# Rows moved to the experts in drained bursts, later values prepared in the loop, extra matmuls in the last routing

### What is the reference?

```python
# block 0, xt is layernorm(x); block 3 is alike, with silu(g) * u in place of gelu
gates = softmax(xt @ gate_w)                      # (2048, 8)
top_v, top_i = top_k(gates, 2); top_v /= sum(top_v)
h  = gelu(einsum('nd,edf->enf', xt, fc_w))        # f = 512
eo = einsum('enf,efd->end', h, proj_w)            # back to 128
x  = x + sum(top_v * eo of the two experts chosen)
# block 1 and block 3 attention need V = ctx @ Wv + bv, from the context alone
x  = x + attention(layernorm(x), ctx, ...)
```

### Which lines change?

The 32 moves of a layer are cut into seven groups by token tile (5, 1, 1, 1, 2, 2 and 4 tiles, two moves each) in place of four. In layer 0 GpSimd starts groups 1, 4 and 6 only when the group before has landed, which makes bursts of 10, 6, 8 and 8 moves, and the pauses between single moves are gone there; in layer 1 it waits after the first ten, and the last four tiles are moved between the first four puts. Slots get nine kinds in place of six, and the loads wait for the group that the next slots need. The counts of the first half are evaluated after the scaling of the second half's rows. The values for block 3 (`values(1)`) and the shares of the second half are evaluated inside the slot loop in place of before it, and TensorE no longer waits for those values. In layer 1 TensorE does 16, 9, 9 and 10 matmuls with ones in the routing, and 10 in place of 14 ahead of the loop. The key rows are stored at slot 16 in place of slot 8.

```diff
--- before.py
+++ after.py
@@ -34,25 +34,25 @@
 SLOTS = (TILES * P * TOPK + PARTIAL) // P
-SOON = 6
-SOON_ONLY = -(-(SOON * P * TOPK - PARTIAL) // P)
-FIRST_ONLY = -(-(GT * P * TOPK - PARTIAL) // P)
-THREE_ONLY = -(-(GT * P * TOPK * 3 // 2 - PARTIAL) // P)
+MOVED = (0, 5, 6, 7, 8, 10, 12, TILES)
+BURSTS = ((1, 4, 6), (1,))
+FILLED = [-(-(tiles * P * TOPK - PARTIAL) // P) for tiles in MOVED[1:-1]]
 FIRST_DONE = (GT * P * TOPK * 3 // 2 + PARTIAL) // P
-KINDS = 6
-
-COUNTED = ((SOON - 1, GT - SOON), (GT // 2 - 1, GT // 2))
+KINDS = 9
+
+COUNTS = 4
+COUNTED = ((4, 1), (1, 2))
 SPARE = 8
 USED = TILES * TOPK
 SEGMENTS = KINDS * E
 RING = 4
 YRING = 2 * RING
 STEPS = SLOTS - 3
-MOVES = TOPK * GT
 PAUSE = 192
 PACED = 3 * YRING
-WARM = 14
+WARM = 10
+LATER_VALUES = (2, 3, 4, 5)
 FIRST_M = (1, 2, 6, 7)
 LATE_AT = 5
@@ -81,7 +81,7 @@
 ROUNDS = STEPS // RING
 YROUNDS = STEPS // YRING
-ROWS_AT = 2 * RING
+ROWS_AT = 4 * RING
 EPS = 1e-5
 FILL = -float(2 ** 100)
 ROUND = 1.5 * 2.0 ** 23
...
@@ -425,6 +425,16 @@
         def y_slot(layer, t):
             return (Y if layer or t // YRING % 2 == 0 else YA)[:, t % YRING, :]
+        def landed(layer, group):
+
+            def moves(groups):
+                return sum(TOPK * (MOVED[i + 1] - MOVED[i]) for i in groups if i % RING == group % RING)
+            return 16 * (layer * moves(range(len(MOVED) - 1)) + moves(range(group + 1)))
+
+        def values_at(i, b):
+            at = (b + GB) % B if i else b
+            return bank[3 - i][:, at * P:(at + 1) * P]
+
         def turned_at(i):
             half = bank[4 + i % 2][:, 0:F2 // 2] if i < LAST else bank[6][:, i % 2 * F2 // 2:(i % 2 + 1) * F2 // 2]
             return half.bitcast(BF16)
@@ -492,14 +502,11 @@
                 if layer:
                     sp.wait_ge(dest_ready, base)
-                sp.wait_ge(scattered[0], 16 * TOPK * SOON * (layer + 1))
+                sp.wait_ge(scattered[0], landed(layer, 0))
                 for t in range(SLOTS):
-                    if t == SOON_ONLY:
-                        sp.wait_ge(scattered[1], 16 * TOPK * (GT - SOON) * (layer + 1))
-                    if t == FIRST_ONLY:
-                        sp.wait_ge(scattered[2], 16 * (MOVES // 2) * (layer + 1))
-                    if t == THREE_ONLY:
-                        sp.wait_ge(scattered[3], 16 * (MOVES // 2) * (layer + 1))
+                    if t in FILLED:
+                        group = FILLED.index(t) + 1
+                        sp.wait_ge(scattered[group % RING], landed(layer, group))
                     if t >= RING:
                         sp.wait_ge(dest_ready, base + t - RING + 1)
                     load(t)
@@ -671,10 +678,10 @@
             def scatter(layer, group, tile, choice):
                 pool.wait_ge(const_ready, 3)
-                pool.wait_ge(routed, GROUPS * layer + (2 if group > 1 else 1))
+                pool.wait_ge(routed, GROUPS * layer + (2 if tile >= GT else 1))
                 pool.indirect_dma_start(
                     out=xw_dram, out_offset=bass.IndirectOffsetOnAxis(ap=slot_i[:, choice, tile:tile + 1], axis=0),
-                    in_=XW[:, tile, :], in_offset=None).then_inc(scattered[group], 16)
+                    in_=XW[:, tile, :], in_offset=None).then_inc(scattered[group % RING], 16)
             def put(layer, t):
@@ -701,30 +708,29 @@
                 if layer == 0:
                     pool.wait_ge(pads_out, 16 * ((E * TILES + SPARE) // RING))
                 pool.wait_ge(routed, GROUPS * layer + 1)
-                for tile in range(GT):
+                last = len(MOVED) - 2
+                for tile in range(MOVED[1]):
                     for choice in range(TOPK):
-                        scatter(layer, 0 if tile < SOON else 1, tile, choice)
-                pool.wait_ge(scattered[0], 16 * TOPK * SOON * (layer + 1))
-                if layer == 0:
-                    pause()
-                else:
-                    pool.wait_ge(ex_xc, SLOTS + 1)
-                pool.wait_ge(routed, GROUPS * layer + 2)
-                for tile in range(GT, GT + GT // 2):
-                    for choice in range(TOPK):
-                        scatter(layer, 2, tile, choice)
-                        pause()
-                if layer == 0:
-                    for tile in range(GT + GT // 2, TILES):
+                        scatter(layer, 0, tile, choice)
+                for group in range(1, last + (layer == 0)):
+                    if group in BURSTS[layer]:
+                        pool.wait_ge(scattered[(group - 1) % RING], landed(layer, group - 1))
+                    if group >= RING:
+                        pool.wait_ge(scattered[group % RING], landed(layer, group - RING))
+                    if layer and group == RING - 1:
+                        pool.wait_ge(ex_xc, SLOTS + 1)
+                    for tile in range(MOVED[group], MOVED[group + 1]):
                         for choice in range(TOPK):
-                            scatter(layer, 3, tile, choice)
-                            pause()
+                            if layer and group >= RING - 1:
+                                pause()
+                            scatter(layer, group, tile, choice)
+                pool.wait_ge(scattered[last % RING], landed(layer, last - RING))
                 for t in range(SLOTS):
                     put(layer, t)
-                    if layer and t < GT // 2:
+                    if layer and t < TILES - MOVED[last]:
                         for choice in range(TOPK):
                             pause()
-                            scatter(layer, 3, GT + GT // 2 + t, choice)
+                            scatter(layer, last, MOVED[last] + t, choice)
                     if t < PACED:
                         pause()
...
@@ -1182,14 +1187,15 @@
                 dve.wait_ge(r_read, 1)
                 split3([rparts[:, i, :] for i in range(PARTS)], rrow).then_inc(r_evac, 1)
-            def values(i):
+            def values(i, batches=range(B)):
                 dve.wait_ge(setup_mm, B + 5 if i else 3)
-                for b in range(B):
-                    v = bank[3 - 3 * i][:, b * P:(b + 1) * P].rearrange("p (c h d) -> p c h d", c=HC, h=HPC)
+                for b in batches:
+                    v = values_at(i, b).rearrange("p (c h d) -> p c h d", c=HC, h=HPC)
                     dve.tensor_tensor(VB[:, b, :, 0:HPC * DK].rearrange("p c (h d) -> p c h d", h=HPC), v,
                                       chunk_mask[:, :].unsqueeze(1).unsqueeze(3).broadcast_to([P, HC, HPC, DK]), ALU.mult)
                     ins = dve.tensor_copy(VB[:, b, :, HPC * DK:VW], chunk_mask[:, :].unsqueeze(1).broadcast_to([P, HC, HPC]))
-                ins.then_inc(setup_evac, 1)
+                if B - 1 in batches:
+                    ins.then_inc(setup_evac, 1)
             def quantise(p):
...
@@ -1335,29 +1341,28 @@
                         table_out(layer)
                     link(dve.tensor_reduce(slot_f[:, k, :], pick[:, :, :], AX.X, ALU.add))
                 dve.tensor_copy(slot_i[:, :, half_tiles], slot_f[:, :, :]).then_inc(routed, 1)
-                if g == 0:
-                    first_counts(count)
+                return count
             FLOOR = -0.5 + 0.5 / P
             CEIL = (P - 1) / P - 0.5 + 0.5 / P
             def first_counts(count):
-                link(dve.tensor_copy(c68[:, :, :], count))
+                link(dve.tensor_copy(c5678[:, :, :], count))
                 dve.tensor_tensor(home2[:, :], c8, home[:, :], ALU.add)
-                dve.tensor_scalar(ends[:, 1:3, :], c68[:, :, :], 1.0 / P, FLOOR, ALU.mult, ALU.add)
+                dve.tensor_scalar(ends[:, 1:5, :], c5678[:, :, :], 1.0 / P, FLOOR, ALU.mult, ALU.add)
                 link(dve.tensor_scalar(ce8[:, :], c8, 1.0 / P, CEIL, ALU.mult, ALU.add))
-                dve.tensor_scalar(ends[:, 1:3, :], ends[:, 1:3, :], ROUND, -ROUND, ALU.add, ALU.add)
+                dve.tensor_scalar(ends[:, 1:5, :], ends[:, 1:5, :], ROUND, -ROUND, ALU.add, ALU.add)
                 link(dve.tensor_scalar(ce8[:, :], ce8[:, :], ROUND, -ROUND, ALU.add, ALU.add))
...
@@ -1414,10 +1419,11 @@
             def router(layer, g):
                 choices(layer, g)
-                places(layer, g)
+                count = places(layer, g)
                 if g == 0:
                     dve.wait_ge(rstd_ready, 3 * layer + 2)
                     ln_scaled(half(1))
+                    first_counts(count)
                     shares(layer, g)
             def experts(layer, ups):
@@ -1453,13 +1459,8 @@
                 dve.wait_ge(in_experts[layer], 16 * (len(ups) + 1) * E)
                 for t in range(RING):
                     weights(t)
-                if layer == 0:
-                    values(1)
-                shares(layer, 1)
                 destinations(0)
                 done_counts(layer)
-                if layer == 0:
-                    split_row()
                 for t in range(SLOTS):
```

(46 more changed lines are left out.)

### What did one profiled run look like?

One profiled execution on the slowest core, in us unless ns is written; L12 is line 12 of the kernel. 1 busy time (PEld: TensorE's weight loads), 2 busy tenths in 40 slices (PEclk: granted clock), 3 DMA queues, 4 the chain that ended last, 5 costly groups with the idle time before them and its releaser, 6 DMA issues.

```text
span 610.2 us, 12226 instructions
## 1 busy us (share of the span) xinstructions
PE 532.3 (87%) x3768; PEld 457.4 (75%) x3769; DVE 408.0 (67%) x1452; ACT 240.0 (39%) x551; POOL 273.1 (45%) x505
## 2 busy tenths in 40 slices
PE   4999990699998699999999978999995499999992
PEld 2678750699997499888987856766784189999992
DVE  8888852233447995466678868878787765655573
ACT  3455510355554444434443223355550043333330
POOL 3464378666657306910000010445625768774332
PEclk9999855599999899989998989999996599999997
DMA  9998012122252300000000350002100132211234
GB/s 293 378 329 262 17 53 66 49 71 69 70 141 97 106 1 1 2 0 1 1 2 0 119 158 1 2 1 91 50 0 19 57 71 64 65 56 53 78 108 122
DMA packets 48152, 47.65 MB, mean 78 GB/s; under 512 B 6470, under 2 KB 37603, under 8 KB 47942
## 3 DMA queue, kind: packets, MB, share of 16 engines
q1 hardware_dynamic: 43558, 37.68, 21.0%
q0 software_dynamic: 4544, 9.38, 4.7%
HBM read 27.53 MB, written 19.51 MB: 77 GB/s over the span
## 4 chain that ended last, share of the span: by engine, by line
PE 73%; DVE 18%; issue 3%; another core or an unknown queue 3%; ACT 1%; DMA 1%; DVEq 0%; POOL 0%; POOLq 0%; SPq 0%; ACTq 0%
PE bank L2396 16%; PE bank L2407 10%; PE bank L1981 8%; PE bank L2177 4%; PE bank L2222 4%; PE bank L2261 4%; PE bank L2250 2%; PE bank L1970 2%; PE bank L1971 2%; PE bank L1972 2%; PE bank L2384 1%; PE bank L2319 1%; DVE stats L1101 1%; PE bank L2212 1%
## 5 line engine op out<-in xcount | busy, mean ns | idle before, releaser
L2396 PE MATMUL bank<-xT,wcur 128*128 128x128 f32 x936 | 120.6, 280 | 3.9 <-ACT xT L883 3.7
L2396 PEld LDWEIGHTS bank<-xT,wcur 128*128 128x128 f32 x936 | 113.6, 196 | 4.9 <-ACT xT L883 4.3
L691 POOL DMA_INDIRECT yt<-Y,dest_i x62 | 61.6, 994 | 57.8 <-ACT Y L899 34.7
L634 POOL TENSOR_SCALAR var_eps<-mv 128x4 f32<-128x4 f32 (+2 forms) x12 | 2.9, 238 | 184.6 <-DVEq L1807 97.4
L675 POOL DMA_INDIRECT xw<-XW,slot_i x64 | 63.2, 987 | 26.2 <-issue 16.3
L967 ACT ACTIVATE hT<-bank,b_cols 128x512 f32<-128x512 f32 x64 | 43.9, 688 | 63.7 <-PE bank L1972 63.2
L1434 DVE COPY wcur<-WA 128x512 f32 x78 | 38.1, 490 | 43.6 <-PE bank L2396 40.1
L1981 PE MATMUL bank<-WC,hT 128*128 128x128 f32 x512 | 64.8, 282 | 0.0
L1981 PEld LDWEIGHTS bank<-WC,hT 128*128 128x128 f32 x512 | 62.3, 197 | 1.4
L1577 DVE SCALAR_TENSOR_TENSOR X<-bank,G,X 128x128 f32<-128x128 f32 x128 | 36.0, 343 | 32.9 <-PE bank L1981 28.3
L1449 DVE TENSOR_TENSOR hT<-gb,bank 128x512 f32<-128x512 f32 x39 | 26.8, 687 | 40.1 <-ACT gb L888 36.9
(11 more groups left out here) (405 smaller groups left out, 1169.5 us busy)
## 6 DMA issues: line engine op xcount, KB each, us to landing
xw<-pad_rows SPq DMA_DIRECT2D x34, 260.0 KB, 4.6
xrow<-xw SPq DMA_DIRECT2D x78, 65.0 KB
WA<-in_fc_dram SPq DMA_DIRECT2D x16, 256.0 KB, 4.9
YT<-yt SPq DMA_DIRECT2D x16, 256.0 KB, 3.6
WA<-in_pj_dram SPq DMA_DIRECT2D x8, 256.0 KB, 5.6
WB<-in_fc_dram SPq DMA_DIRECT2D x8, 256.0 KB, 4.4
WB<-in_pj_dram SPq DMA_DIRECT2D x8, 256.0 KB, 6.2
X<-in_x_dram SPq DMA_DIRECT2D x2, 512.0 KB, 4.4
```

The lines of the kernel that those rows point to most:

```text
L691: pool.indirect_dma_start(out=yt_dram, out_offset=bass.IndirectOffsetOnAxis(ap=dest_i[:, t:t + 1], axis=0), in_=y_slot(layer, t), in_offse ...
L2396: ins = pe.matmul(dst, wcur[:, s4, at:at + P], xT[s4 % 2][:, :], start=True, stop=True)
```

### How long did it take before?

| what | before |
|---|---|
| median of 3 runs | 612.52 us (612.04 to 613.9) |
| profiled execution, its own time | 612.42 us |
| span of the profiled execution | 610.2 us |
| mean granted TensorE clock | 0.924 |
| TensorE busy | 532.3 us, 87% |
| VectorE busy | 408.0 us, 67% |
| GpSimd busy | 273.1 us, 45% |
| ScalarE busy | 240.0 us, 39% |
| 64 moves to the sorted buffer | 63.2 us of GpSimd |
| 62 recorded puts of results | 61.6 us of GpSimd |

### What was expected?

TensorE in both expert loops was taken to set the end, so each loop's start and feeding count. 12 us (first layer) + 4 us (last routing) = 16 off 612.5, less some 2 for late groups: 598 us, range 590 to 608.

### Did it help?

Run time stayed within half a per cent, down by 0.41%.

| what | before | after |
|---|---|---|
| median, 20 runs each | 613.12 us | 610.16 us |
| ratio of the changed kernel to the one before | | 0.9959, 95% interval 0.9942 to 0.9977 |
| profiled execution, its own time and its span | 612.42 us, 610.2 us | 611.6 us, 609.5 us |
| last down matmuls of the first expert loop begin | 188.09 us | 188.84 us |
| first slot's up matmul of the second expert loop | 489.92 us | 489.12 us |

What follows compares the result with a forecast made beforehand.

Steps and rivals of the forecast that it cites:

- TensorE's 16.5 us of idle time: First routed layer, before the first slot at 108.3 us: TensorE waits for small ScalarE copies whose inputs are long made.
- The reading of the train: First routed layer: moves run unbroken, one each 1.26 us, and ScalarE's gaps begin some 15 us into them.
- the first slot would be transposed near 95 us and activated near 99 us: First expert loop: without the gaps the load bounds the first slot, about 95 us; first activation near 99, not 116 us.
- ten moves and a wait end the stops: First routed layer: ten moves, then a wait for landing, break the train before the point where the gaps begin.
- The 12 us that the sum kept for the first layer: First routed layer: of the first activation near 99 in place of 116 us, 12 us was expected to stay.
- the puts start near 120 us: First expert loop: 32 moves cost 40 us, three drains about 2 us each, so puts start no earlier than before.
- The puts were to end near 180 us: First expert loop: 39 puts at 1.3 to 1.6 us each end near 180 us.
- The 2 us for late groups of slots: Some 2 us taken off the forecast's 16 us gain because groups of slots come late.
- The last routing, 4 us: Last routing: ones holding the clock up give back about 2.5 us, the broken train perhaps 1.5 us.
- The way to the other side: First routed layer: gaps stay, drains delay last groups, slots from 17 on and puts stall; about 616 us; slower 0.07.
- the engines' own supply: First routed layer: the gaps were read as the engines' own supply being held up behind the moves.

### Why was the prediction wrong?

The forecast was 598 us from 612.5; the kernel takes 610.16 us. The main cause: indirect transfers of GpSimd that follow each other closely (one in 1.27 us) stop ScalarE and VectorE for 2 to 7 us at a time, and bursts of eight do this as the longer train did. The change moved these stops from before the first slot into the first nine slots. With 16 such transfers put into the quiet part of the loop TensorE was busy 6.4 of 20 us; with as many memsets in their place, which took about as long (17.8 us in all against 20.1), 20.0 of 20.

- **That TensorE's 16.5 us of idle time were no computation but stops of ScalarE, tied to the moves: right.** With the later moves held back TensorE ran from 98 to 110 us without a break; with one move in 2.1 us no stop was left while the moves ran, and the first slot came at 94.4 us. The reading of the train was off in two points. Of the 9.6 us before the copy at 93.2 us only some 4 were a stop: the copy came 5.8 us behind the start of the matmuls that it reads, and 2.1 us behind it in the changed kernel. And the train did not run at one move in 1.26 us throughout. From 94.4 us on the kernel before had a memset behind each move, one move in 1.52 us, and the two gaps of 9.4 and 4.2 us fell there, so this spacing stops the engines as well:

```profile
105.94 0.27 POOL L697 MEMSET mfill<- 128x192 f32 x1
...
106.50 0.97 POOL L675 DMA_INDIRECT xw<-XW,slot_i  x1 [0.28 <-POOL mfill L697]
```

- **That the first slot would be transposed near 95 us and activated near 99 us: right.** 95.9 and 98.2 us, against 108.3 and 115.9 before. With the old schedule of moves the first slot went back to 105.4 us, so the first ten moves and the wait behind them did this. Some luck was in it: of four other kernels with the same schedule up to there, three had a stop of 4.3 or 4.4 us in the second burst and began at 98.3 to 98.9 us, and one at 95.4.
- **That ten moves and a wait end the stops: this step failed.** It was read from the fact that the stops begin some 15 us into the train. That held for the first burst and was no rule for the rest. The third and fourth burst, eight moves each, brought stops of 4.7, 2.3 and 6.5 us on ScalarE, and one of 5.3 us fell into the first puts. Three slots took 23.8 us in place of 5.7, and a lead of 17.5 us turned into 0.7 us behind; TensorE also came out of the stops at half clock (granted 0.53 from 110 to 120 us). The 12 us that the sum kept for the first layer measured as less than nothing in the trace: the last down matmuls start at 188.84 us against 188.09.
- **That the puts start near 120 us: right** (120.9 us). What I did not price is that puts behind the slots catch up at 1.5 us each, and that one more stop of 5.3 us falls there; where memsets had held the puts back, TensorE was busy 15 of 25 us while they caught up. The puts were to end near 180 us; the last one starts at 193.6 us, as from 132 us on they nearly all keep to the slots' 1.9 us. The 2 us for late groups of slots were not lost: TensorE is busy 60 of 60 us from 130 to 190 us.
- **The last routing, 4 us: too much.** From the last logits of the first half to the first slot it is 31.3 us before and 28.9 after, 2.4 us. With ones the transposes and logits of the second half take 2.1 and 1.9 us in place of 2.3 and 3.6, as forecast, but the stretch is just as short without ones (28.8 us). What shortened it is thus the rest of the change there, the wait after ten moves or the counts evaluated later. TensorE's wait for the second half's scaled rows is 2.66 us before and 1.80 us without the ones, which fits the later counts with 0.8 or 0.9 us; the rest was not taken apart.
- **The way to the other side, that the stops do not come from the train and stay, and that slots from 17 on and the puts stall, with 616 us:** the stops stayed, but they do come from the transfers, and no later slot stalled. The kernel before had paid for them already, so keeping them cost the expected gain and no more.

What stays open: by which path the transfers stop the two engines. I had written of the engines' own supply. The Trainium skill says, in "Runtime: NRT & Kernel Launch", section "Instruction fetch mechanics", that the engines' instructions come in by DMA in blocks of 16 KiB. One instruction queue of the trace agrees in size (22 packets, 0.36 MB), the other has about half of it per packet (27 packets, 0.22 MB), and no run here shows that their packets are late in the stops. The small gain of 0.4% is not split safely either. It does not need the bursts: with the old schedule of moves in the first layer and the rest of the change the kernel took 609.7 us (0.9969 of the kernel before, 0.9934 to 1.0004). Without the ones it took 615.3 us, against 611.3 us of the kernel before in runs beside it, which credits the ones with about 1%, and one profile could not say where.

### What carries over to other kernels?

When a stop moves away from one place, look where the transfers that ran beside it went: if they run as closely as before, the stop goes with them, and the lead is given back within a few steps. Test a suspected cause by putting it where all is quiet, with a control that keeps the issuing engine just as busy. Slowing the transfers down cured the stops here but was no gain by itself, 616.6 us, as what waits for them then came late. Less to transfer, or more room in front of the first consumer, would be the next thing to try; no run here did.

### What did the runs show of the hardware?

- Indirect transfers of 128 rows from GpSimd, each some 0.96 us of its time: at one in 1.27 us ScalarE and VectorE stop together for 2 to 7 us at a time (TensorE 6.4 of 20 us busy with sixteen of them); at one in 1.52 us it was mixed, with a stop of 9.4 us on ScalarE in the kernel before, TensorE busy 15 of 25 us in one stretch of another kernel and 19.1 of 20 in one of a third; at one in 1.9 or 2.1 us no stop was seen.
- The first ten moves did no visible harm, from 74.8 to 87.4 us, though VectorE ran small instructions densely there (48 in 12 us, busy 8.90 us).
- Memsets of 1024 numbers on GpSimd, back to back, did not stop an engine, but VectorE's weight copies beside them took longer (one took 1.13 us, beside 0.43 us without them), and VectorE was busy 11.70 us in 20 against 7.59 in the changed kernel. TensorE did not feel it.
